# Graph attention followed by dense attention: the dense stage's attention entries taken two at a time

**Profiler page.** How to read it: one execution, slowest core, us unless ns; L and a number is a source line. 1 busy time by engine, 2 the same in 40 slices (tenths; PEclk the granted TensorE clock), 3 DMA queues, 4 the chain that set the end, 5 groups by cost and what they waited for, 6 DMA issues and landing times.

```text
span 1995.5 us, 30396 instructions
## 1 busy us (share of the span) xinstructions
PE 1796.5 (90%) x9744; PEld 1120.2 (56%) x9744; DVE 1418.3 (71%) x2877; ACT 1041.9 (52%) x2392; POOL 526.8 (26%) x477
## 2 busy tenths in 40 slices
PE   4999999999999999406999999999999999999996
PEld 3555555555555555104566666666666666666664
DVE  2888888888888887624667676766676667666653
ACT  4454454544544554205566655665566656665552
POOL 0000000000000000058255435553464346533100
PEclk9999999999999999857999999999999999999998
DMA  3333333333333334233313331334223422342011
GB/s 95 147 133 133 133 133 134 133 133 133 133 134 134 133 133 144 91 112 121 116 46 118 116 132 54 111 116 134 70 93 116 137 77 89 110 137 80 12 48 58
DMA packets 105618, 220.23 MB, mean 110 GB/s; under 512 B 12707, under 2 KB 74549, under 8 KB 105461
## 3 DMA queue, kind: packets, MB, share of 16 engines
q1 hardware_dynamic: 96148, 205.52, 29.9%
q10 hardware_dynamic: 9312, 12.79, 1.8%
HBM read 154.32 MB, written 63.95 MB: 109 GB/s over the span
## 4 chain that ended last, share of the span: by engine, by line
PE 34%; issue 7%; ACT 6%; DVE 5%; DMA 4%; POOL 2%; ACTq 1%; SPq 0%; DVEq 0%; POOLq 0%
PE a_ps_f L1263 12%; PE a_ps_p L1314 6%; PE a_ps_o L1327 6%; PE a_ps_s L1303 6%; PE a_ps_m L1263 3%; ACT a_prob L1196 2%; DVE a_raw L1465 2%; ACT a_h L1146 2%; DMA a_rdn_all<-rdn_rows_scratch 1%; DMA a_raw<-raw_scratch 1%; DVE a_prob L1422 1%; DMA a_hmean<-hmean_scratch 1%; ACTq L1172 1%; ACT a_guest L1208 1%; ACT a_s_hi L1160 1%
## 5 line engine op out<-in xcount | busy, mean ns | idle before, releaser
L770 DVE SCALAR_TENSOR_TENSOR g_prob<-g_g_all,g_qb,g_adjT 128x512 f32<-128x512 f32 x768 | 516.6, 743 | 114.1 <-PE g_ps_o L642 113.5
L642 PE MATMUL g_ps_o<-g_prob,g_h 128*33 128x512 f32 x1536 | 348.9, 595 | 0.0
L1196 ACT ACTIVATE a_prob<-a_prob,a_neg_max 128x512 f32<-128x512 f32 x384 | 273.5, 714 | 121.5 <-DVE a_neg_max L1422 121.5
L1422 DVE CUSTOM_DVE_ANT_0 a_prob<-a_ps_s,a_mask 128x512 f32<-128x512 f32 x384 | 249.0, 686 | 80.2 <-PE a_ps_s L1303 79.7
L1314 PE MATMUL a_ps_p<-a_ident,a_prob 128*128 128x128 f32 x1536 | 210.8, 280 | 13.6 <-ACT a_prob L1196 13.6
L1409 DVE SCALAR_TENSOR_TENSOR a_s_lo<-a_ps_f,a_b_cols,a_s_hi 128x512 fp32r<-128x512 f32 x96 | 72.1, 751 | 202.8 <-ACT a_s_hi L1160 164.6
L1314 PEld LDWEIGHTS a_ps_p<-a_ident,a_prob 128*128 128x128 f32 x1536 | 165.0, 141 | 86.7 <-issue 59.0
L379 POOL TENSOR_TENSOR g_rstd<-g_mv,g_minus_half 128x4 f32<-128x4 f32 x16 | 23.3, 1456 | 715.2 <-DVE g_mv L690 699.7
L1327 PE MATMUL a_ps_o<-a_probT,a_v 128*64 128x512 f32 x768 | 207.8, 620 | 0.5 <-DVE a_context L1447 0.5
L642 PEld LDWEIGHTS g_ps_o<-g_prob,g_h 128*33 128x33 f32 x1536 | 82.3, 110 | 197.2 <-issue 167.9
L1202 ACT ACTIVATE a_probT<-a_ps_p 128x512 f32<-128x512 f32 x192 | 114.1, 594 | 138.8 <-PE a_ps_p L1314 138.4
(11 more groups left out here) (147 smaller groups left out, 3742.5 us busy)
## 6 DMA issues: line engine op xcount, KB each, us to landing
g_g_all<-g_rows_scratch SPq DMA_DIRECT2D x96, 512.0 KB, 5.4
raw_scratch<-g_raw SPq DMA_DIRECT2D x16, 794.0 KB, 5.0
a_raw<-raw_scratch SPq DMA_DIRECT2D x16, 794.0 KB, 7.2
g_xin<-x SPq DMA_DIRECT2D x16, 768.0 KB, 7.5
h_scratch<-g_h SPq DMA_DIRECT2D x16, 768.0 KB, 3.3
gate_scratch<-g_gate SPq DMA_DIRECT2D x16, 768.0 KB, 7.4
a_gate<-gate_scratch SPq DMA_DIRECT2D x16, 768.0 KB, 8.8
a_h<-h_scratch SPq DMA_DIRECT2D x16, 768.0 KB, 9.4
```

The costliest lines, as they stand in the source:

```text
L642: pe.matmul(ps_o[pr % 2][64 * a:64 * a + GE + 1, :], h2[att.parity][:, m, h], prob[:, n % 8], start=m == 0, stop=m == NT - 1).then_inc(pro ...
L770: dve.scalar_tensor_tensor(out=prob[:, n % 8], in0=g_all[:, g_slot(b, pr) + a], scalar=qb[p][:, m, h:h + 1], in1=adjT[p][:, m], op0=ALU.ma ...
L1196: act.activation(tile, tile, ACT.Exp, bias=neg_max[:, h, t:t + 1], scale=-1.0, accum_out=den[:, h, t:t + 1]).then_inc(exp_done.sem, 1)
L1422: dve.tensor_tensor_reduce(out=prob[:, prob_slot(b, g, t, a)], in0=ps_s[a][:, :], in1=mask[b.parity][:, t], scale=-1.0 / AE ** 0.5, scalar ...
```

**Old kernel.**

- time, median of 3: 1997.96 us (1997.74 to 1999.64)
- profiled execution: time, span: 1998.84 us, 1995.5 us
- PE / PEld busy: 1796.5 us (90%) / 1120.2 us (56%)
- DVE / ACT / POOL busy: 1418.3 us (71%) / 1041.9 us (52%) / 526.8 us (26%)
- mean granted TensorE clock: 0.968
- DMA: 220.23 MB, mean 110 GB/s
- costliest dense groups on PE: transposes of probabilities 210.8 us, attention products 207.8 us, first score terms 95.6 us, q and k products 124.9 + 114.8 + 114.4 us

**Task.**

```python
# x: (16, 512, 384) f32, adj: (16, 512, 512) bool, about 2 neighbours a row
h = relu(layernorm(x))
x = x + graph_layer(h, adj)      # 12 heads of 32, tanh, leaky relu, softmax over adj, elu, gate
h = relu(layernorm(x))
x = x + dense_layer(h, adj)      # the stage that is changed

def dense_layer(h, adj):         # 6 heads of 64
    q, k, v = heads(h @ Wq + bq), heads(h @ Wk + bk), heads(h @ Wv + bv)
    scores = einsum('bhqd,bhkd->bhqk', q, k) / sqrt(64) + where(adj, 0, -9e15)
    probs = softmax(scores, -1)
    ctx = einsum('bhqk,bhkd->bhqd', probs, v)      # heads side by side again
    return ctx @ Wf + bf
```

**Patch.** The entries of the dense stage are taken in steps of two. In a step TensorE does the scores of both entries, then the weight products (or transposes of `f`) and projections of both, then both sets of transposes of probabilities, then both attention products. Scores and transposed probabilities share four banks, two by the parity of the entry: the transposes wait for the row maxima that free their banks, and the next scores wait for the evacuations of the transposes. ACT and DVE take their work in a matching order: maxima and exponentials of both entries first, then the evacuations, with the rest placed around them, and each elu comes one entry later. The arithmetic is the same.

```diff
--- before.py
+++ after.py
@@ -860,8 +860,7 @@
         def psum(name, dims=(512,)):
             return ctx.enter_context(nc.psum_tensor("a_" + name, [P, *dims], F32))
 
-        ps_s = [psum(f"ps_s{i}") for i in range(2)]
-        ps_p = [psum(f"ps_p{i}") for i in range(2)]
+        ps_e = [psum(f"ps_e{i}") for i in range(4)]
         ps_o = psum("ps_o")
         ps_m = psum("ps_m")
         ps_f = [psum(f"ps_f{i}") for i in range(2)]
@@ -955,7 +954,7 @@
         NORM_AT = 2
         SHARE_AT = {1: (0, 1), 2: (2, 3)}
         EXP_AT = (2, 3, 4, 5)
-        ELU_AT = (3, 4, 5, 6)
+        ELU_AT = (4, 5, 6, 7)
 
         block = ctx.enter_context(nc.Block())
 
@@ -972,6 +971,10 @@
             n = e - lag
             batch, n = (att, n) if n >= 0 else (tail, n + E)
             return None if batch is None else (batch, n)
+
+        def entry_bank(n, a):
+
+            return ps_e[2 * (n % 2) + a]
 
         def projected_at(e):
             return [t for t in range(NT) if PROJECT_AT[t] == e]
@@ -1199,7 +1202,7 @@
             def evacuate(b, n):
                 act.wait_ge(probT_ready.sem, probT_ready.done(b, 2 * n + 1))
                 wait_probT_used(act, b, n, 0)
-                act.activation(probT[:, 2 * (n % 2)], ps_p[0][:, :], ACT.Copy).then_inc(probT_act.sem, 1)
+                act.activation(probT[:, 2 * (n % 2)], entry_bank(n, 0)[:, :], ACT.Copy).then_inc(probT_act.sem, 1)
 
             def lone_share(b, t):
                 act.wait_ge(raw_in.sem, raw_in.done(b, 16))
@@ -1213,36 +1216,43 @@
                 act.activation(guest[:, t], feat[:, t], ACT.Exp, bias=-1.0).then_inc(ex_done.sem, 1)
 
             def slot(att, f, tail, pre):
-                for e in range(E):
-                    turned = entry_at(att, tail, e, NT)
-                    if turned is not None:
-                        evacuate(*turned)
-                    pair = pair_at(att, tail, e, 5)
-                    if pair is not None:
-                        context_hi(*pair)
-                    if att is not None:
-                        exponentials(att, e, 0)
-                        exponentials(att, e, 1)
-                    for step, lag in ((store_rdn, 1), (spread_rdn, 2)):
-                        pair = pair_at(att, tail, e, lag)
-                        if pair is not None:
-                            step(*pair)
+                def front(e):
                     if att is not None and e in V_AT:
                         values(att, V_AT.index(e))
                     if att is not None and e in LAST_QK_AT:
                         front_qk(att, 2 * (APAIRS - 1) + LAST_QK_AT.index(e))
-                    if pre is not None and e in SHARE_AT:
-                        for t in SHARE_AT[e]:
-                            lone_share(pre, t)
-                    if pre is not None and e in EXP_AT:
-                        exponential(pre, EXP_AT.index(e))
                     if f is not None:
-                        if e == NORM_AT:
-                            front_norm(f)
                         for k in TRANSPOSE_AT.get(e, ()):
                             front_transposed(f, k)
                         if e in QK_AT:
                             front_qk(f, QK_AT.index(e))
+
+                for step in range(0, E, 2):
+                    entries = (step, step + 1)
+                    if att is not None:
+                        exponentials(att, step, 0)
+                        exponentials(att, step, 1)
+                    front(step)
+                    if att is not None:
+                        exponentials(att, step + 1, 0)
+                        exponentials(att, step + 1, 1)
+                    for e in entries:
+                        turned = entry_at(att, tail, e, NT)
+                        if turned is not None:
+                            evacuate(*turned)
+                    front(step + 1)
+                    for e in entries:
+                        for action, lag in ((store_rdn, 1), (spread_rdn, 2), (context_hi, 5)):
+                            pair = pair_at(att, tail, e, lag)
+                            if pair is not None:
+                                action(*pair)
+                        if pre is not None and e in SHARE_AT:
+                            for t in SHARE_AT[e]:
+                                lone_share(pre, t)
+                        if pre is not None and e in EXP_AT:
+                            exponential(pre, EXP_AT.index(e))
+                        if f is not None and e == NORM_AT:
+                            front_norm(f)
 
             run_slots_ahead(act, slot)
 
@@ -1295,23 +1305,29 @@
                 if t == 0:
                     pe.wait_ge(qk_hi.sem, qk_hi.done(b, 2 * g + 2))
                     pe.wait_ge(qk_lo.sem, qk_lo.done(b, 2 * g + 2))
-                pe.wait_ge(max_done.sem, max_done.done(b, 2 * e))
+                pe.wait_ge(probT_act.sem, probT_act.done(b, e - 5))
+                pe.wait_ge(probT_dve.sem, probT_dve.done(b, e - 5))
+                if b.index == 0:
+                    pe.wait_ge(max_done.sem, max_done.done(b, 2 * e - 2))
                 cols = slice(t * P, (t + 1) * P)
                 for i, (q, k) in enumerate(((s_hi[0], s_hi[1]), (s_hi[0], s_lo[1]), (s_lo[0], s_hi[1]))):
                     for a in range(2):
                         rows = slice(64 * a, 64 * a + AE)
-                        mm = pe.matmul(ps_s[a][:, :], q[rows, g, cols], k[rows, g, :], start=i == 0, stop=i == 2)
+                        mm = pe.matmul(entry_bank(e, a)[:, :], q[rows, g, cols], k[rows, g, :], start=i == 0, stop=i == 2)
                         if i == 2:
                             mm.then_inc(score_ready.sem, 1)
 
-            def turn_prob(b, n):
+            def turn_prob(b, n, att, e):
                 g, m = n // NT, n % NT
                 if m == 0:
                     pe.wait_ge(exp_done.sem, exp_done.done(b, 8 * (g + 1)))
                 for a, evacuated in enumerate((probT_act, probT_dve)):
-                    pe.wait_ge(evacuated.sem, evacuated.done(b, n))
+                    if att is not None:
+                        pe.wait_ge(max_done.sem, max_done.done(att, 2 * e + a + 1))
+                    else:
+                        pe.wait_ge(evacuated.sem, evacuated.done(b, n - 1))
                     for t in range(NT):
-                        mm = pe.transpose(ps_p[a][:, t * P:(t + 1) * P],
+                        mm = pe.transpose(entry_bank(n, a)[:, t * P:(t + 1) * P],
                                           prob[:, prob_slot(b, g, t, a), m * P:(m + 1) * P], ident[:, :])
                     mm.then_inc(probT_ready.sem, 1)
 
@@ -1339,25 +1355,32 @@
                                              for k in range(KT)]).then_inc(f_ready.sem, 1)
 
             def slot(att, f, tail, pre):
-                for e in range(E):
+                for step in range(0, E, 2):
+                    entries = (step, step + 1)
                     if att is not None:
-                        scores(att, e)
-                    for step, lag in ((turn_prob, NT), (attend, NT + 1)):
-                        entry = entry_at(att, tail, e, lag)
+                        for e in entries:
+                            scores(att, e)
+                    for e in entries:
+                        if att is not None and e in V_AT:
+                            values(att, V_AT.index(e))
+                        if att is not None and e in LAST_QK_AT:
+                            front_qk(att, 2 * (APAIRS - 1) + LAST_QK_AT.index(e))
+                        if f is not None:
+                            for k in TRANSPOSE_AT.get(e, ()):
+                                front_transpose(f, k)
+                            if e in QK_AT:
+                                front_qk(f, QK_AT.index(e))
+                        if tail is not None:
+                            for t in projected_at(e):
+                                project(tail, t)
+                    for e in entries:
+                        entry = entry_at(att, tail, e, NT)
                         if entry is not None:
-                            step(*entry)
-                    if att is not None and e in V_AT:
-                        values(att, V_AT.index(e))
-                    if att is not None and e in LAST_QK_AT:
-                        front_qk(att, 2 * (APAIRS - 1) + LAST_QK_AT.index(e))
-                    if f is not None:
-                        for k in TRANSPOSE_AT.get(e, ()):
-                            front_transpose(f, k)
-                        if e in QK_AT:
-                            front_qk(f, QK_AT.index(e))
-                    if tail is not None:
-                        for t in projected_at(e):
-                            project(tail, t)
+                            turn_prob(*entry, att, e)
+                    for e in entries:
+                        entry = entry_at(att, tail, e, NT)
```

(54 more changed lines are left out.)

**Effect.** The kernel now needs 6.7% more time.

The changed kernel takes 2129.41 us (median of 4, 2128.18 to 2135.55) against 1997.85 us: a ratio of 1.0667, 95% interval 1.065 to 1.0683, so 6.7% or 131.6 us slower. The forecast was 1953 us.

What follows compares the result with a forecast made beforehand. The prediction took TensorE to bound the dense stage. Fewer changes of kind save 69 us, projections sharing a bank cost 24 us, net 45 us off 1997.85 us: 1953 us, range 1925 to 1985.

Steps and rivals of the forecast that it cites:

- TensorE bounds the dense stage where the change acts: Dense stage: TensorE busy 63.33 us of a 65 us stretch at full clock; DVE (45.30) and ACT (39.45) have room.
- Fewer changes between kinds of work save 0.18 us each: TensorE in the dense stage: 24 changes of kind a batch instead of 48, saving 4.3 us a batch, 69 us over 16.
- Two projections through one bank in step 6: Second projection waits at ps_m for DVE's two hT_lo and residual add behind four row maxima: 1.5 us a batch, 24 us.
- The shared banks cost little: Each step's maxima finish under 3.4 to 4.5 us of products before transposes need their banks, so sharing should cost little.
- The strongest way to slower: Shared banks chain each step; ACT or DVE falls behind in most of six steps, 96 us plus 24: 2049 us; slower 0.08.

**Why the prediction was wrong.**

The changed kernel took 2129.41 us, 131.6 us more than before, where 1953 us had been forecast. The main cause is one transfer that the forecast did not look at. It added to TensorE's own work only one new wait, for the bank of the projections; a wait for a DMA stood in it at nothing, without a reason, and this is the step that failed. The inverted softmax denominators go to DRAM and come back broadcast over the partitions, three times a batch. The change put the issue of that read at the end of ACT's step, and at the same time the projection that ends a slot, and with it the next slot's loads, ahead of it. For the second pair of heads it was issued 4.9 us ahead of the loads before; it is now issued 2.5 us behind the first of them and takes 16.43 us, and DVE, then TensorE, stand still. Putting the issue of these reads earlier in ACT's step, so that it came ahead of the loads, gave 2023.64 instead of 2129.41 us, 105.8 us of the 131.6; leaving it late and holding the loads gave 2028.18 us; and the kernel before with only the issue of these reads put late took 2175.42 us, without steps of two.

Point by point:

- *TensorE bounds the dense stage where the change acts.* Right for the kernel before (63.33 busy us in 65). But it was read as room on all others. The room of an engine says nothing on the lead time of a transfer: the broadcast had 12.7 us between its issue (1437.54) and its use (1450.24), which no share of busy time shows. In the changed kernel it is issued at 1431.99 and TensorE begins to wait for the product at 1440.64, 8.7 us later; the 7.0 us that the transfer took without loads ahead of it would have met this, the 16.43 us did not.
- *Fewer changes between kinds of work save 0.18 us each, 0.72 us in a step of two.* The mechanism was right and the size a little low: a step with three products took 11.13 us against 11.97 us for the same work in two entries, 0.84 us, or 81 us over the 96 steps against the forecast 69. The Trainium skill, TensorEngine Tiling (Array Packing), Key Properties, says that changing the tiling mode drains TensorE. The trace agrees in kind: scores work on 64 rows, transposes on 128 by 128, attention products on 64 columns, and each join costs. It does not separate the drain from other parts of a change.
- *Two projections through one bank in step 6 cost 1.5 us a batch, 24 us in all.* Wrong in place and in size: the projections waited 2.4 us in 13 slots for the bank. The wait was in step 6, but at the third transpose of h, and it was 3.7 us in a slot of the changed kernel (48.0 us in 13). With the broadcast ahead of the loads it was 81.9 us in all. Its source was not the order inside the step: putting the transposes ahead of the scores as well left the time at 2021.52 us. DVE came late from step 4, where the change had put two elu steps behind a_c_lo, at the time of GpSimd's mask; with the elu steps two entries later, the broadcast still ahead of the loads, the time fell from 2023.64 to 1955.75 us. The forecast had taken DVE to start each step's maxima when the scores are there, and had not summed what DVE has behind them in each step.
- *The shared banks cost little.* Right: of TensorE's waits none of note is for the release of a bank by the row maxima, and with steps of two and shared banks kept, and broadcast, elu steps, transposes of h and projections moved, 1933.63 us were reached.
- *The strongest way to slower was ACT or DVE behind in most steps, 2049 us.* The side came true, but not by this way, and the chance of 0.08 was far too low. The two stalls sit in one place each of a slot and are long, and long stalls have a price of their own that was not in the sum: the granted clock. It was 1.00 from 1000 to 1850 us before and 0.91 after. Behind the 8.55 us stall eight attention matmuls took 4.27 us instead of 1.87, and twelve score matmuls 2.39 instead of 1.60.

For one slot in the middle of the stage: the new waits are 8.8 us (the mean of the twelve full waits for the context multiply) and 3.7 us, less 1.7 us of old ones (22.1 us in 13 slots: 11.0 for the maxima, 9.9 for exponentials, 1.2 others), less 6 x 0.84 = 5.0 us saved, which makes 5.8 us. Measured is more: from 1068.68 to 1908.38 us the long wait ends twelve times, so a slot takes 76.3 us, 10.8 us above the 65.6 us of before. The missing 5.0 us fit the stretches at lower clock. In one slot, behind the two waits, attention products took 2.40 us and scores 0.79 us more than at full clock, a projection 1.16 us (2.72 for 1.56) and four transposes of h 0.42 us (1.08 for 0.66), 4.8 us together. This is argued from these rows and not run by itself. The whole loss is less than 16 times 10.8 us because the last slots have no loads of a next one: from 1977 us on the wait for the context multiply is 0.9 to 2.2 us, and once 6.0 us.

Why the broadcast slows behind the loads: it landed after 7.0 us with no load in flight and after 15.1 to 16.4 us behind them. It is on ACT's queue and they are on SP's. From 1436 to 1440 us, with both under way, the DMA engines of the changed kernel were busy 96% and moved 394 GB/s. The Trainium skill, DMA: Bandwidth & Descriptors, Issuing engines are not separate DMA queues, says that transfers of all issuing engines run on the same 16 DMA engines and interleave. The runs agree: another queue gave the small transfer no way past. How the engines share their time between the two was not measured.

**What to carry to other kernels.**

When work is regrouped, list every small transfer that an engine waits for, its issue and its use, and look which bulk transfers are issued between or just ahead of it; keep it ahead of them, or hold them until it has landed. Then sum each in-order engine's work step by step and not over the stage: one overfull step stalls the bound engine, which then also pays in granted clock. A change that comes out slower may still hold its gain: here steps of two came out 3.4% faster than the kernel before (1933.63 us) once the broadcast, the elu steps, the first transposes and the projections were placed for them. These moves were not tried on the kernel before; but there TensorE waited only 22.1 us in 850, 1.7 us a slot or 27 us in all, so they alone could hardly have given the 67.1 us.

**What the hardware showed that was not expected.**

- A broadcast of 256 KB from DRAM took 7.0 us with no load in flight and 16.4 us when it was issued among 3.5 MB of loads (raw, hmean, gate, h0, adjacency, residual) that another queue issued within 4.1 us.
- With the broadcast ahead of the loads, TensorE was, after its wait of 5.62 us, granted 0.50 of its clock, the 1.2 GHz level, from 1434 to 1438 us, and nine products took 3.22 us instead of 1.56. In the changed kernel the 8.55 us wait was followed by a mean of 0.56 from 1449 to 1456 us.
- An elu operation on DVE took 2.24 us beside GpSimd's mask operation, ending 0.4 us after it, and the next one 0.55 us. With the elu steps two entries later, away from the mask, the mean fell from 956 to 551 ns. In the changed kernel, where a_c_lo stood beside the mask (2.28 us; 0.73 us in a slot of the kernel before), the elu mean was 550 ns already; in the kernel before it was 904 ns.
